# A fused attention and expert kernel: projections two units ahead, V copied once into blocks, low queries padded to 64 keys

**Trace summary.** The page is one execution under the profiler, slowest core; times in us unless marked ns, Lnnn a source line. Parts: engine busy times, 40 slices in busy tenths (PEclk is TensorE's granted clock), DMA queues, the critical chain, the costliest instruction groups (busy, mean ns, idle before and its releaser), DMA issues. The chain is left out here.

```text
span 655.6 us, 22857 instructions
## 1 busy us (share of the span) xinstructions
PE 483.9 (74%) x9255; PEld 407.7 (62%) x9255; DVE 403.7 (62%) x1187; ACT 331.7 (51%) x805; POOL 338.9 (52%) x453
## 2 busy tenths in 40 slices
PE   3778787787777777878776368999999999995000
PEld 2466666565565656667665257888988898884000
DVE  3556767676666676757776146566766676564066
ACT  2366757565757476766765122355455554553000
POOL 3711216555545364555656764277777777677200
PEclk9699999999999999999999659999999999998555
DMA  7121232322322323223221146955666666631298
GB/s 288 34 68 46 59 97 71 115 64 77 107 83 72 91 81 110 73 85 114 76 78 52 49 138 179 296 180 181 218 201 197 197 194 194 195 102 48 75 375 341
DMA packets 61335, 86.94 MB, mean 133 GB/s; under 512 B 11024, under 2 KB 36752, under 8 KB 60944
## 3 DMA queue, kind: packets, MB, share of 16 engines
q1 hardware_dynamic: 49648, 60.47, 30.3%
q0 software_dynamic: 8704, 17.97, 8.2%
q10 hardware_dynamic: 2880, 7.06, 2.7%
HBM read 54.92 MB, written 24.28 MB: 121 GB/s over the span
## 5 line engine op out<-in xcount | busy, mean ns | idle before, releaser
L1027 POOL DMA_INDIRECT expert_results<-YW,XB x144 | 138.1, 959 | 72.0 <-ACT YW L736 37.4
L975 POOL DMA_INDIRECT routed_rows<-STAGE,IDX x128 | 126.1, 985 | 41.8 <-issue 35.2
L988 POOL TENSOR_TENSOR VE<-MV,EPSV 128x4 f32<-128x4 f32 (+1 forms) x35 | 6.8, 195 | 139.1 <-DVE MV L771 139.1
L645 ACT ACTIVATE VH<-BANKS 64x256 f32<-64x256 f32 x64 | 24.3, 379 | 104.6 <-PE BANKS L460 100.8
L736 ACT ACTIVATE YW<-YB,XB 128x128 f32<-128x128 f32 x144 | 46.0, 390 | 59.3 <-DVE YB L957 51.9
L776 DVE TENSOR_REDUCE MX<-BANKS 128x16 f32<-128x1024 f32 x32 | 39.1, 1223 | 42.9 <-PE BANKS L406 42.8
L657 ACT ACTIVATE LATE<-LATE,RQ 128x1024 f32<-128x1024 f32 x64 | 56.4, 929 | 4.6 <-POOL RQ L1003 3.9
L645 ACT ACTIVATE PT<-BANKS 128x512 f32<-128x512 f32 x96 | 55.2, 608 | 2.5 <-PE BANKS L417 1.6
L945 DVE SCALAR_TENSOR_TENSOR HT<-BANKS,LATE,SG 128x256 f32<-128x256 f32 x72 | 34.6, 483 | 34.3 <-ACT SG L726 33.9
L417 PE MATMUL BANKS<-CST,LATE 128*128 128x128 f32 x256 | 35.8, 284 | 22.6 <-ACT LATE L657 22.6
L600 PE MATMUL BANKS<-XCT,LATE 128*128 128x256 f32 x144 | 45.8, 399 | 8.7 <-DVE XCT L951 8.7
(11 more groups left out here) (123 smaller groups left out, 1174.1 us busy)
## 6 DMA issues: line engine op xcount, KB each, us to landing
LATE<-in_experts SPq DMA_DIRECT2D x72, 257.0 KB, 3.1
XB<-routed_rows SPq DMA_DIRECT2D x72, 130.0 KB, 3.0
XCT<-in_inputs_t SPq DMA_DIRECT2D x32, 256.0 KB
YC<-expert_results SPq DMA_DIRECT2D x32, 256.0 KB, 5.9
X<-in_x SPq DMA_DIRECT2D x32, 128.0 KB, 3.6
KB<-QK SPq DMA_DIRECT2D x128, 32.0 KB
out<-X ACTq DMA_DIRECT2D x16, 256.0 KB, 5.5
STAGE<-STAGE SPq DMA_DIRECT2D x7, 512.0 KB, 4.0
```

The lines of the kernel that those rows point to most:

```text
L645: return nc.scalar.activation(dst, src, ACT.Copy)
L975: nc.gpsimd.indirect_dma_start(routed[:, :], bass.IndirectOffsetOnAxis(ap=IDX[:, g.buf, s, t:t + 1], axis=0), STAGE[:, g.buf, s, t, :], No ...
L1027: nc.gpsimd.indirect_dma_start(results[:, :], bass.IndirectOffsetOnAxis(ap=XB[:, b, p, a, DIM + 1:DIM + 2].bitcast(i32), axis=0), YW[:, b ...
```

**Timings so far.**

| what | us |
|---|---|
| median of three runs | 662.52 (662.25 to 664.85) |
| profiled execution's own time | 657.7 |
| its span | 655.6 |
| busy of the span: TensorE | 483.9 (74%) |
| busy of the span: VectorE | 403.7 (62%) |
| busy of the span: ScalarE | 331.7 (51%) |
| busy of the span: GpSimd | 338.9 (52%) |
| TensorE busy from 64 to 128 us, in the first stage | 50.75 of 64 |
| VectorE busy in the same stretch | 45.08 of 64 |
| ScalarE busy in the same stretch | 42.09 of 64 |
| first and last score matmul start at | 15.5 and 345.4 |

**Reference program.**

```python
def attention(x, context, mask, WQ, WK, WV, WO):          # x is normalized before
    q, k, v = (x @ WQ), (context @ WK), (context @ WV)     # each split into 16 heads of 8
    scores = jnp.einsum('bhqd,bhkd->bhqk', q, k) / SQRT_DK
    m = mask[:, None, :, None] + future[None, None, :, :]  # masked queries, and keys after the query
    attn = jax.nn.softmax(jnp.where(m != 0, NEG, scores), axis=-1)
    return jnp.einsum('bhqk,bhkd->bqhd', attn, v).reshape(b, s, d) @ WO

x = x + jnp.tanh(g_xattn[0]) * attention(_layernorm(x), ctx, mask, ...)
x = x + jnp.tanh(g_ffn[0]) * ffn(_layernorm(x), ...)       # two of 8 experts, and a shared one
```

**Change tried.** Q, K and V are computed for unit n + 2 (e) in step n in place of unit n + 1, with two buffers for Q and KB. V comes out of two matmuls of whole tiles instead of 48 small ones, after the output projection and the logits in TensorE's order, and ScalarE lays it with four copies into VX, where each pair of heads has a block of 128 keys by 18 columns (16 of V, two of ones for the sums); VX has four buffers, where VH and VL had two. P of the low tile is padded to 64 keys per head: VectorE fills the upper 32 with one for masked queries and zero for others, and both tiles then are transposed alike (16 transposes in place of 12) and multiplied alike. ScalarE copies four PT banks in a row where it copied three, before the other copies of the step. LOW, its DMA and its GpSimd operation go. The loop has one more step at its start.

```diff
-VC = DK + 1
-
-SETUP = 18
+VW = 2 * DK + 2
+VBUFS = 4
...
-            PH = LATE[:, 0:2 * HEADS * SEQ].rearrange("p (a g c) -> p a g c", a=2, g=4)
-            PL = LATE[:, 2 * HEADS * SEQ:2 * HEADS * (SEQ + HALF)].rearrange("p (a g c) -> p a g c", a=2, g=4)
-            LOW = LATE[:, 2 * HEADS * (SEQ + HALF):2 * HEADS * (SEQ + HALF) + UNITS * TILE]
+            wide = 2 * HEADS * SEQ
+            PH = LATE[:, 0:wide].rearrange("p (a g c) -> p a g c", a=2, g=4)
+            PL = LATE[:, wide:2 * wide].rearrange("p (a g h k) -> p a g h k", a=2, g=4, h=HG)
+            KB = LATE[:, 2 * wide:3 * wide].rearrange("p (a h c) -> p a h c", a=2, h=HG)
...
-            QK = sa("QK", [128, 2, UTOK])
-            KB = sa("KB", [128, HG, UTOK])
+            QK = sa("QK", [128, 3, UTOK])
             MX = sa("MX", [128, 2, 4, HG])
-            PT = sa("PT", [128, 3, 512])
-            VH = sa("VH", [128, 2, 2, UB * 8, VC])
-            VL = sa("VL", [128, 2, HG, UB * 4, VC])
-            R = sa("R", [128, UT * HEADS])
+            PT = sa("PT", [128, 4, 512])
+            VX = sa("VX", [128, VBUFS, 2, 2, HEADS // 2, VW])
+            R = sa("R", [128, UT * 8, 2])
...
-                    f, i, u, w, v = n + 1, n, n - 1, n - 2, n - 3
-                    if is_unit(f + 2):
-                        sp.wait_ge(x_in[f % 2], 16 * (f // 2 + 1))
-                        load_x(f + 2)
-                    if is_unit(f):
-                        sp.wait_ge(qk_out, f + 1)
-                        if f >= 1:
-                            sp.wait_ge(s_ready, f)
+                    e, f, i, u, w, v = n + 2, n + 1, n, n - 1, n - 2, n - 3
+                    if is_unit(e + 2):
+                        sp.wait_ge(x_in[e % 2], 16 * (e // 2 + 1))
+                        load_x(e + 2)
+                    if is_unit(e):
+                        sp.wait_ge(qk_out, e + 1)
+                        if e >= 2:
+                            sp.wait_ge(s_ready, e - 1)
                         for j in range(HG):
-                            sp.dma_start(KB[j::HG, j, :], QK[j::HG, 1, :]).then_inc(kb_in, 16)
-                    if is_unit(f + 2):
-                        sp.wait_ge(v_ready, f + 1)
-                        load_t(f + 2)
+                            sp.dma_start(KB[j::HG, e % 2, j, :], QK[j::HG, 2, :]).then_inc(kb_in[e % 2], 16)
+                    if is_unit(e + 2):
+                        sp.wait_ge(v_ready, e + 1)
+                        load_t(e + 2)
...
-                                    SCORES[cols, g, t, :, k0:], QK[rows, 0, t * TILE + 32 * b:t * TILE + 32 * b + 32],
-                                    KB[rows, :, SEQ * b:SEQ * b + SEQ - k0], start=False, stop=True, tile_position=(32 * g, 32 * b),
+                                    SCORES[cols, g, t, :, k0:], QK[rows, i % 2, t * TILE + 32 * b:t * TILE + 32 * b + 32],
+                                    KB[rows, i % 2, :, SEQ * b:SEQ * b + SEQ - k0], start=False, stop=True, tile_position=(32 * g, 32 * b),
                                     skip_group_check=True)
                     last.then_inc(s_ready, 1)
 
-                def turn_high(u, half):
+                def turn(u, p, half):
 
                     for g in (2 * half, 2 * half + 1):
                         for c in range(2):
                             o = 256 * (g % 2) + 128 * c
-                            last = nc.tensor.transpose(T[half][:, o:o + 128], PH[:, u % 2, g, 128 * c:128 * c + 128], ident)
+                            if p is PH:
+                                cols = PH[:, u % 2, g, 128 * c:128 * c + 128]
+                            else:
+                                cols = PL[:, u % 2, g, 2 * c:2 * c + 2, :]
+                            last = nc.tensor.transpose(T[half][:, o:o + 128], cols, ident)
                     last.then_inc(t_ready, 1)
 
-                def turn_low(u):
-
-                    for g in range(4):
-                        last = nc.tensor.transpose(T[0][:, 128 * g:128 * g + 128], PL[:, u % 2, g, :], ident)
-                    last.then_inc(t_ready, 1)
-
-                def values(f):
-                    ctx_t = XCT[:, f % 2, 1, :]
-                    wv_high = WV.rearrange("p (h j d) -> p j h d", j=2, d=DK)
-                    wv_low = WV.rearrange("p (g j d) -> p j g d", j=HG, d=DK)
...
-
                 def p_v(u):
 
...
+                    for t in reversed(range(UT)):
+                        for hp in range(HEADS // 2):
+                            for b in range(UB):
+                                q = slice(32 * b, 32 * b + 32)
+                                o = 128 * (hp % 4) + 32 * b
+                                c = (t * (HEADS // 2) + hp) * VW
+                                last = nc.tensor.matmul(M0[q, c:c + VW], PT[:, 2 * (1 - t) + hp // 4, o:o + 32],
+                                                        VX[:, u % VBUFS, b // 2, b % 2, hp, :], start=True, stop=True,
+                                                        tile_position=(0, 32 * b), skip_group_check=True)
                     last.then_inc(pv_ready, 1)
...
-                        pe.wait_ge(kb_in, 16 * HG * (i + 1))
+                        pe.wait_ge(kb_in[i % 2], 16 * HG * (i // 2 + 1))
...
-                            pe.wait_ge(pt_out, 3 * u)
-                        turn_high(u, 0)
+                            pe.wait_ge(pt_out, 4 * u - 1)
+                        turn(u, PH, 0)
                     if n >= 3:
                         pe.wait_ge(resid, count(n - 1, 2, UNITS + 1))
                     if n == UNITS + 3:
                         pe.wait_ge(lg_done, UNITS)
                     if is_unit(u):
-                        turn_high(u, 1)
+                        turn(u, PH, 1)
...
-                    if is_unit(f):
-                        pe.wait_ge(t_in[f % 2], 16 * (f // 2 + 1))
-                        if f >= 1:
-                            pe.wait_ge(vs_out, 6 * f)
-                        nc.tensor.matmul(M1[:, 0:UTOK], WQ[:, :], XCT[:, f % 2, 0, :], start=True, stop=True)
-                        nc.tensor.matmul(M1[:, UTOK:2 * UTOK], WK, XCT[:, f % 2, 1, :], start=True, stop=True).then_inc(qk_ready, 1)
                     if is_unit(u):
                         pe.wait_ge(exp_done, 2 * u + 2)
-                        pe.wait_ge(pt_out, 3 * u + 1)
-                        turn_low(u)
-                    if is_unit(f):
-                        pe.wait_ge(qk_out, f + 1)
-                        values(f)
+                        pe.wait_ge(filled, u + 1)
+                        for half in range(2):
+                            pe.wait_ge(pt_out, 4 * u + 1 + half)
+                            turn(u, PL, half)
+                    if is_unit(e):
+                        pe.wait_ge(t_in[e % 2], 16 * (e // 2 + 1))
+                        if e >= 1:
+                            pe.wait_ge(v_out, 4 * e)
+                        nc.tensor.matmul(M1[:, 0:UTOK], WQ[:, :], XCT[:, e % 2, 0, :], start=True, stop=True)
+                        nc.tensor.matmul(M1[:, UTOK:2 * UTOK], WK, XCT[:, e % 2, 1, :], start=True, stop=True).then_inc(qk_ready, 1)
                     if is_unit(u):
-                        pe.wait_ge(pt_out, 3 * u + 2)
+                        pe.wait_ge(pt_out, 4 * u + 4)
...
+                    if is_unit(e):
+                        pe.wait_ge(qk_out, e + 1)
+                        for t in range(UT):
+                            last = nc.tensor.matmul(M1[:, t * DIM:(t + 1) * DIM], XCT[:, e % 2, 1, t * TILE:(t + 1) * TILE], WV,
+                                                    start=True, stop=True)
+                        last.then_inc(v_ready, 1)
                     if is_unit(u):
-                        pe.wait_ge(pt_out, 3 * u + 3)
-                        pe.wait_ge(vs_out, 6 * (u + 1))
-                        if u == 0:
-                            pe.wait_ge(low_done, 1)
+                        pe.wait_ge(v_out, 4 * (u + 1))
                         p_v(u)
...
                 def p_out(u, c):
-                    act.wait_ge(t_ready, 3 * u + c + 1)
+                    act.wait_ge(t_ready, 4 * u + c + 1)
                     if c == 0 and u >= 1:
                         act.wait_ge(pv_ready, u)
                     copy(PT[:, c, :], T[c % 2][:, :]).then_inc(pt_out, 1)
 
                 def soften(i):
                     act.wait_ge(rs_done, stats_taken(i - 1))
-                    for t, p in ((1, PH), (0, PL)):
+                    for t, p in ((1, PH[:, i % 2]), (0, PL[:, i % 2, :, :, 0:HALF])):
                         act.wait_ge(sub_done, 2 * i + 2 - t)
-                        nc.scalar.activation(p[:, i % 2, :, :], p[:, i % 2, :, :], ACT.Exp, scale=RQ[:, i % 2, t:t + 1]).then_inc(exp_done, 1)
...
-                        p_out(u, 0)
-                        p_out(u, 1)
+                        for c in range(4):
+                            p_out(u, c)
                     if is_unit(w):
```

(93 more changed lines are left out.)

17 lines of the change are left out of this document (3 added, 14 removed).

**After the run.** Run time went down by 5.3%.

The changed kernel takes 628.72 us (median of ten runs, 623.89 to 634.04) against 663.5 us (ten runs, 660.86 to 667.15): a ratio of 0.9469, 95% interval 0.9438 to 0.9501. It is 5.3% faster, about 35 us; 44 us were forecast. The profiled execution of the changed kernel took 633.7 us, with a span of 631.9 us, some 5 us more than the median; that of the kernel before took 657.7 us, some 5 us less than its median. So the two profiles differ by 24 us where the medians differ by 35.

A forecast was written before the change was run, and what follows sets the result against it. The prediction took a loop through all engines, 10.54 us a unit, to bound the attention stage. Savings of 40 us over 31 units and 5 us at the start, less 1 us lead-in, gave 662.5 - 44 = 619 us, range 606 to 638.

The forecast's parts named there:

- the K transfer would leave the loop: Attention stage: K's DMAs into blocks get a whole unit more, ending TensorE's 1.46 us idle before the next scores.
- ScalarE's wait for P times V would go because V has four buffers: ScalarE, attention stage: four V buffers in place of two end its wait before V's copy, 46.6 us in 14 units.
- The sum of 8.5 us for TensorE: TensorE's step: 10.54 - 1.46 - 0.41 - 1.15 + 0.4 + 0.6 leaves 8.5 us, said not to be reached.
- 9.0 us for the chain over the other engines: PT copies, projection out, statistics, GpSimd's scale and ScalarE's normalized rows form a chain of 9.0 us, an estimate.
- The size of the gain in a step: Attention stage: 1.3 us off each of 31 units, 40 us.
- V in few matmuls and the padded low tile about cancel: TensorE: V's small matmuls, 1.15 us, become two of about 0.4 us; four more transposes add 0.6 us.
- 5 us for GpSimd's mask: Start: GpSimd's 14.09 us masking of low keys goes, so the first exponentials no longer wait for it; 5 us gained.
- 1 us for the extra step: Start: one more step of lead-in costs 1 us.
- the scatters and experts would stay: After the attention stage: the scatters that follow and the expert stage stay as they are.

**Why the prediction was right in its direction and range, and where it failed.**

The main cause of the 35 us is that TensorE no longer waits, in each step of the first stage, for two things: ScalarE's exponentials, which now stand ahead of V's copies, and K's transfer, which now has a unit more of time. On the kernel before, the exponentials' place alone brought 662.4 us to 639.3 us, the lead of two units alone to 650.9 us, and both to 625.4 us, the same as the changed kernel's 628.7 us within the intervals.

**That the K transfer would leave the loop.** The forecast's main term: the transfer, 4.9 us from the QK copy to the next scores, gets a unit more of time. Right in mechanism: the changed kernel doesn't wait for K, and with the lead put back to one unit in it TensorE waits 41.6 us for K in 20 steps and the time is 683.2 us. But as the main term it was wrong. With the lead alone the kernel before gained 11.5 us of the 35.

**That ScalarE's wait for P times V would go because V has four buffers.** The failing step. The wait was seen, and given to the wrong edit. With V's buffers cut to three, so that ScalarE waits again (32.9 us in 24 waits), the changed kernel takes 627.4 us, no more than with four; ScalarE's wait for GpSimd's scale, behind V's copies, fell from 44.3 to 10.4 us instead. What mattered was what stood behind the wait: V's copies and then the exponentials, for which TensorE's transposes waited 18.8 us in 19 steps of the kernel before. The change puts the exponentials ahead of the copies, worth 23 us by itself; the prediction didn't name that edit, and its sum has no term for the transposes' wait.

**The sum of 8.5 us for TensorE, and 9.0 us for the chain over the other engines.** TensorE's 8.5 us came out near, partly by luck. Two steps of the changed kernel in which TensorE never stood idle for want of a releaser took 8.41 and 8.39 us. But the sum left out the transposes' wait, some 0.85 us a step (18.8 us in 22 steps), and it priced the work too low: V's two matmuls take 0.69 us and not 0.4, four more transposes 0.46 us and not 0.6, and P times V, said to stay near its size, went from 1.3 to 1.7 us, in all 0.6 us a step more. These errors point opposite ways and largely offset each other. The chain doesn't set the step: with 28 matmuls of the low P times V taken out of TensorE's program, its busy time kept at 488 us and the other engines' work unchanged, the mean step was 8.81 us and the kernel took 606.2 us.

**The size of the gain in a step.** The forecast took 1.3 us off a step and 0.97 us came, a mean of 9.61 us. TensorE stands idle with nothing to release it, 22.8 us from 64 to 300 us against 8.5 us before, and with the 28 matmuls fewer none of that was left. So a price of 22 us lies on the length of the program, and the sum had priced matmuls by their busy time alone. That 628.7 us lies inside 606 to 638 is in part luck too: 23 us came from an edit without a term, and this price, also without one, took much of it back.

**That V in few matmuls and the padded low tile about cancel.** The forecast had 0.75 us less for V and 0.6 us more for four transposes. That they cancel in time was right: with only the lead and ScalarE's order changed the time is 625.4 us, so all the rest of the change together brings nothing that can be measured. V's side is near what was said, 0.75 us in each of 31 steps, 23 us in all: with V in 24 small matmuls again the changed kernel took 671.1 us, and less the slower form of those matmuls (1.65 us in place of 1.08) some 24 us are left, an estimate. The padded low tile (12 matmuls more in P times V, four more transposes, a fourth PT copy, VectorE's fill) must then cost about as much; that was worked out and not measured by itself. The count of V's matmuls was wrong, 48 in place of 24, without effect on the sum, which used the durations.

**The start: 5 us for GpSimd's mask, less 1 us for the extra step.** The first exponentials start at 22.73 in place of 26.96, 4.2 us sooner, and with the mask still made by GpSimd and a lead of two units at 27.03. By the third unit's scores less is left: they were reduced at 36.01 in place of 38.98, and at 37.72 with the mask kept and the lead of two. But the changed kernel with three V buffers, whose start is the same, reached this point at 34.25, so single executions differ here by as much as the mask is worth, and its share is not settled.

**That the scatters and experts would stay.** Right as far as the traces tell: from the last maximum to the end the profiled executions show 309.7 us before and 317.2 us after, but with only ScalarE's order, only the lead, or both changed it was 313.1 to 313.7 us, and with three V buffers 312.8 us. No cost of the change shows there.

**What to carry to other kernels.**

When a wait of an engine looks large, look at what stands behind it in that engine's order and who waits for that: a long wait before copies that nobody needs soon was worth nothing here, and the same wait ahead of exponentials that TensorE needs lengthened the step. Moving the urgent work ahead of the copies gave two thirds of this gain (23 of 35 us), before any buffer was added. And where TensorE runs hundreds of small matmuls in each step, price them by their number in the program as well as by busy time, and leave a reserve for idle stretches that were hidden under waits as long as other engines set the pace.

**What the runs showed of the hardware.**

The trace shows a float32 matmul as two records, a transpose as one. TensorE stood idle without any releaser for up to 1.6 us in the midst of a run of small matmuls, about once in 10 us, in the changed kernel. This idle time rose with the number of matmuls in the program, though not in proportion: from 64 to 300 us the changed kernel and its variants show 0 us with 6951 matmul records in all (its low P times V in wide matmuls), 22.8 us with 8743, 27.3 us with 10151 (V in 24 matmuls) and 48.8 us with 11687 (V in 48). From the first to the second TensorE's busy time stayed the same. The kernel before with lead and order changed shows 20.4 us with 9255. Where TensorE waits for others in each step it is less: 8.5 us in the kernel before, 7.6 us with the lead alone and 9.1 us with the order alone (9255 records each), and 4.7 us in the changed kernel with a lead of one unit (8743). That the stops fall into these waits is the likely reason. The idle time vanished from the score matmuls when only P times V was given fewer matmuls, so it isn't a matter of one matmul's shape. The trace has a queue of its own for instructions, q8, and one of its packets of 0.02 MB moved close to the stop from 216.27 to 217.19, between 214 and 218 us (queue, packets, MB, share of 16 engines):

```profile
q8 instruction: 1, 0.02, 2.4%
```

By the trace's DMA records this packet has 16,384 bytes and starts at 214.4, and TensorE goes on at 217.19; the same pairs further on are 225.3 and 227.66, 235.1 and 237.74. Each of the 24 stops from 64 to 305 us ends 2.3 to 3.0 us after such a packet's start, and 1.2 to 1.6 us after its end, though only 13% of the time lies 2.3 to 3.0 us behind one. It is so in the other kernels' traces: 146 of their 148 stops in the same stretch end 2.1 to 3.1 us after one. Not every packet brings a stop: there are 47 packets to the 24 stops, and 38 with none where P times V had fewer matmuls. So the stops are very likely waits for the program's next block. That was read from these times and the counts, and no run changed the supply by itself. The Trainium skill, in "Runtime: NRT & Kernel Launch", section "Instruction fetch mechanics", says that each engine's instructions come in 16 KiB blocks and that the cost of a block's boundary is mostly hidden. The packets' size agrees; that the cost is hidden doesn't hold here by this reading, where 22 us came back with a shorter program and TensorE as long busy.

The other surprise is the clock. In the changed kernel it was granted in full from 64 to 256 us (1.00). With a lead of one unit, and waits of 1.2 to 2.9 us before the scores, its mean was 0.89 from 192 to 256 us, in an execution of 691.5 us, and with 48 small V matmuls, and stops of up to 2.4 us, 0.87 from 64 to 128 us: the lower of its two levels, 1.2 GHz, for part of the time. Where the granted clock was 0.50 (239.5 to 241.5 us, with the lead of one unit), eight transposes took 1.97 us in place of 1.09. So a new wait on TensorE can cost more than its own length.
